# Scores of a windowed attention: from one full-array matmul per time block to two 64-row matmuls into two PSUM banks

## What was changed

The queries of one block now hold all 128 rows four times (`QD[:, t, g, :]`), copy g masked to a head pair in each 64-row half; the keys are held in two copies instead of four, even and odd heads. A block is two matmuls of 64 rows and 96 columns, one from each half of the array, into two banks. A call of `scores` covers four blocks and two banks (p = 0..3), and three banks still serve, in the order of `BANK`. The scores of pair p wait for the exponential of step 2p-2. The copies of Q run over 128 partitions with a scale; those of K are two a tile instead of four. The rows of the V weights and bias are reordered to match, and the zero fill of `QD` is gone.

```diff
 ...
-            for h in range(Q4):
-                rows = slice(TB * h, TB * h + TB)
-                i = act.activation(a0.QD[rows, 0, :, h, :], pA[rows, :].rearrange("p (t c) -> p t c", t=NT),
-                                   ACT.Identity, bias=a0.bias[rows, 0:1])
+            for g in range(Q4):
+                i = act.activation(a0.QD[:, 0, :, g, :], pA[:, :].rearrange("p (t c) -> p t c", t=NT),
+                                   ACT.Identity, bias=a0.qb[:, g:g + 1], scale=a0.qmask[:, g:g + 1])
 ...
+BANK = (0, 1, 2, 0, 2, 1, 0, 2)
 ...
-        pM = [pb(f"pM{n}", [P, 2, R4, W0]) for n in range(NBM)]
+        pM = [pb(f"pM{n}", [P, R4, 2, W0]) for n in range(NBM)]
 ...
-            def scores(it, a, m):
-                if m >= NBM:
-                    pe.wait_ge(exped, NM * it + m - NBM + 1)
-                elif not first(it, 1):
-                    pe.wait_ge(exped, NM * it - (NM - 1 - m) % NBM)
-                p = pM[m % NBM]
-                for i in range(2):
-                    t = 2 * m + i
-                    pe.matmul(p[:, i, :, :], QD[:, a, t, :, :].rearrange("p n t -> p (n t)"),
-                              KM[:, a, :, TB * t:TB * t + W0], start=(i == 0), stop=False, skip_group_check=True)
-                pe.matmul(p[:, :, :, :].rearrange("p i r c -> p (i r c)"), sh.identb[:, :],
-                          mask[:, :, :].rearrange("p a c -> p (a c)"), start=False, stop=False,
-                          skip_group_check=True).then_inc(scored, 1)
+            def scores(it, a, p):
+                if not (first(it, 1) and p == 0):
+                    pe.wait_ge(exped, NM * it + 2 * p - 1)
+                for i in range(R4):
+                    t = R4 * p + i
+                    for h in range(2):
+                        rows = slice(64 * h, 64 * h + 64)
+                        pe.matmul(pM[BANK[2 * p + h]][:, i, :, :], QD[rows, a, t, :, :].rearrange("p n t -> p (n t)"),
+                                  KM[rows, a, :, TB * t:TB * t + W0], start=(i == 0), stop=False, skip_group_check=True)
+                for h in range(2):
+                    pe.matmul(pM[BANK[2 * p + h]][:, :, :, :].rearrange("p i r c -> p (i r c)"), sh.identb[:, :],
+                              mask[:, :, :].rearrange("p a c -> p (a c)"), start=False, stop=False,
+                              skip_group_check=True).then_inc(scored, 1)
 ...
-                        scores(it, a, m)
+                        if m % 2 == 0:
+                            scores(it, a, m // 2)
                         if m:
                             lower(it, m - 1)
 ...
-                dst = E[:, :, :].rearrange("p r (t c) -> p t r c", t=NT)[:, 2 * m:2 * m + 2, :, 0:W0]
-                act.activation(dst, pM[m % NBM][:, :, :, :], ACT.Exp, scale=HD0 ** -0.5).then_inc(exped, 1)
+                p, h = m // 2, m % 2
+                dst = E[:, :, :].rearrange("p r (t c) -> p t r c", t=NT)[:, R4 * p:R4 * p + R4, 2 * h:2 * h + 2, 0:W0]
+                act.activation(dst, pM[BANK[m]][:, :, :, :], ACT.Exp, scale=HD0 ** -0.5).then_inc(exped, 1)
 ...
-                        for r in rs:
-                            i = act.activation(KM[:, s, r, LEFT:LEFT + D], pP[:, :], ACT.Identity, bias=kb[:, r:r + 1], scale=rmask[:, r:r + 1])
-                        if rs[-1] == R4 - 1:
+                        i = act.activation(KM[:, s, v, LEFT:LEFT + D], pP[:, :], ACT.Identity, bias=kb[:, v:v + 1], scale=kmask[:, v:v + 1])
+                        if v == 1:
                             i.then_inc(KM_ready, 1)
 ...
-                copy_k((0, 1))
+                copy_k(0)
                 early_sums(1)
                 soft(5)
-                copy_k((2, 3))
+                copy_k(1)
 ...
```

More of the change, by code:

```diff
@@ L162, in _ @@
                 pool.dma_start(gates_row[0:1, 4 + n:5 + n], io[g].rearrange("(a n) -> a n", a=1)).then_inc(small_loaded, 16)
-            pool.memset(a0.QD[:, :, :, :, :], 0.0).then_inc(a0.padded, 1)
             pool.memset(a0.KM[:, :, :, 0:LEFT], 0.0).then_inc(a0.padded, 1)
@@ L205, in _ @@
             act.activation(sh.tanh_g[:, :], gates_in[:, :], ACT.Tanh).then_inc(gates, 1)
-            act.wait_ge(a0.padded, 5)
+            act.wait_ge(a0.padded, 4)
             act.wait_ge(a0.q_done, 1)
-            for h in range(Q4):
-                rows = slice(TB * h, TB * h + TB)
-                i = act.activation(a0.QD[rows, 0, :, h, :], pA[rows, :].rearrange("p (t c) -> p t c", t=NT),
-                                   ACT.Identity, bias=a0.bias[rows, 0:1])
+            for g in range(Q4):
+                i = act.activation(a0.QD[:, 0, :, g, :], pA[:, :].rearrange("p (t c) -> p t c", t=NT),
+                                   ACT.Identity, bias=a0.qb[:, g:g + 1], scale=a0.qmask[:, g:g + 1])
             i.then_inc(a0.QD_ready, 1)
@@ L215, in _ @@
             act.wait_ge(a0.k_done, 1)
-            for r in range(R4):
-                i = act.activation(a0.KM[:, 0, r, LEFT:LEFT + D], pA[:, :], ACT.Identity, bias=a0.kb[:, r:r + 1], scale=a0.rmask[:, r:r + 1])
+            for v in range(2):
+                i = act.activation(a0.KM[:, 0, v, LEFT:LEFT + D], pA[:, :], ACT.Identity, bias=a0.kb[:, v:v + 1], scale=a0.kmask[:, v:v + 1])
             i.then_inc(a0.KM_ready, 1)
@@ L327, in _ @@
             dve.wait_ge(a0.w_turned, 1)
-            dve.tensor_copy(a0.wT[:, :, :].rearrange("p w n -> p (w n)"), pA[:, :]).then_inc(a0.w_ready, 1)
+            dve.tensor_copy(a0.wT[:, 0:2, :].rearrange("p w n -> p (w n)"), pA[:, 0:2 * P])
+            dve.tensor_copy(a0.wT[:, 2, :].rearrange("p (g h x) -> p h g x", g=Q4, h=BPT),
+                            pA[:, 2 * P:3 * P].rearrange("p (h g x) -> p h g x", g=Q4, h=BPT))
+            dve.tensor_copy(a0.wT[:, 3, :], pA[:, 3 * P:4 * P]).then_inc(a0.w_ready, 1)
             dve.wait_ge(spread, 1)
-            dve.tensor_scalar(a0.kb[:, :], a0.rmask[:, :], a0.bias[:, 1:2], None, ALU.mult)
+            dve.tensor_scalar(a0.kb[:, :], a0.kmask[:, :], a0.bias[:, 1:2], None, ALU.mult)
             dve.wait_ge(constants, 1)
@@ L473, in __init__ @@
         self.wnat, self.bias, self.bias_row = sb("wnat", [P, 4, P]), sb("bias", [P, 4]), sb("bias_row", [4, P])
-        self.QD, self.KM, self.v = sb("QD", [P, 2, NT, Q4, TB]), sb("KM", [P, 2, R4, KPAD]), sb("v", [P, KPAD])
+        self.QD, self.KM, self.v = sb("QD", [P, 2, NT, Q4, TB]), sb("KM", [P, 2, 2, KPAD]), sb("v", [P, KPAD])
         self.wsort, self.wT = sb("wsort", [P, P]), sb("wT", [P, 4, P])
-        self.gbo, self.kb = sb("gbo", [P, 1]), sb("kb", [P, R4])
+        self.gbo, self.kb, self.qb = sb("gbo", [P, 1]), sb("kb", [P, 2]), sb("qb", [P, Q4])
         self.ctx, self.xn = sb("ctx", [P, 2, D]), sb("xn", [P, 2, D])
@@ L480, in __init__ @@
         self.quad, self.identR = sb("quad", [P, P]), sb("identR", [P, P], F32R)
-        self.rmask = sb("rmask", [P, R4])
+        self.rmask, self.kmask, self.qmask = sb("rmask", [P, R4]), sb("kmask", [P, 2]), sb("qmask", [P, Q4])
         self.zeroed, self.loaded, self.step = sem("zeroed"), sem("loaded"), sem("const_step")
@@ L495, in load @@
             for b in range(BPT):
-                eng.dma_start(self.bias_row[w:w + 1, S * b:S * b + S], io["L0_xattn_b" + name[1]].rearrange("(a p) -> a p", a=1)).then_inc(self.loaded, 16)
+                src = io["L0_xattn_b" + name[1]]
+                if w == 2:
+                    dst = self.bias_row[w:w + 1, :].rearrange("a (g h x) -> a h g x", g=Q4, h=BPT)[:, b, :, :]
+                    src = src.rearrange("(a g x) -> a g x", a=1, g=Q4)
+                else:
+                    dst, src = self.bias_row[w:w + 1, S * b:S * b + S], src.rearrange("(a p) -> a p", a=1)
+                eng.dma_start(dst, src).then_inc(self.loaded, 16)
     def build(self, pool):
@@ L500, in build @@
         st.mark(pool.memset(self.win[:, :], 0.0))
+        st.mark(pool.memset(self.qmask[:, :], 1.0))
         st.done(pool.memset(self.rmask[:, :], 1.0))
@@ L513, in build @@
             keep(self.rmask[rows, :], HD0 - 1, [[HD0, R4]], -1, 0.0)
+            keep(self.qmask[rows, :], TB * (n % 2), [[-2 * HD0, Q4]], 1, 0.0)
+            keep(self.qmask[rows, :], 2 * HD0 - 1 - TB * (n % 2), [[2 * HD0, Q4]], -1, 0.0)
+        st.done(pool.tensor_tensor(self.kmask[:, :], self.rmask[:, 0:2], self.rmask[:, 2:4], ALU.add))
         self.steps = st.n
@@ L524, in sort @@
             rows = slice(S * b, S * b + S)
-            for n in range(2):
-                src = self.wnat[rows, 3, S * b + TB * n:S * b + TB * n + TB].rearrange("p (r d) -> p r d", r=R4)
-                dst = self.wsort[rows, :].rearrange("p (r n d) -> p r n d", r=R4, n=Q4)[:, :, 2 * b + n, :]
+            for v in range(2):
+                src = self.wnat[rows, 3, S * b:S * b + S].rearrange("p (g v d) -> p g v d", g=Q4, v=2)[:, :, v, :]
+                dst = self.wsort[rows, :].rearrange("p (r g d) -> p r g d", r=R4, g=Q4)[:, 2 * b + v, :, :]
                 i = dve.tensor_copy(dst, src)
@@ L530, in sort @@
```

(19 more changed lines are left out.)

## The computation

```python
q = _pointwise(Wq, bq, x)                       # x: layer norm of the input, 32 batches x 64 channels x 512 times
k = _pointwise(Wk, bk, cond); v = _pointwise(Wv, bv, cond)
k = pad(k, (8, 7)); v = pad(v, (8, 7))          # WINDOW = 16, HEADS = 8, 8 channels per head
idx = arange(T)[:, None] + arange(16)[None, :]
dots = einsum('bhdt,bhdtw->bhtw', qh, k[:, :, idx]) * 8 ** -0.5
out = einsum('bhtw,bhdtw->bhdt', softmax(dots, -1), v[:, :, idx])
return _pointwise(Wo, bo, out)
```

## The kernel as it stood

| what | before |
|---|---|
| time, median of 3 runs | 894.55 us (893.3 to 896.3) |
| profiled execution | 896.9 us, span 895.1 us |
| busy share of the span | TensorE matmul 89%, VectorE 81%, ScalarE 66% |
| stretch 180 to 220 us (first attention) | of 40 us: TensorE matmul 39.39, VectorE 33.46, ScalarE 31.42 busy; granted clock 1.00 |
| waits in 140 to 340 us, TensorE | for the key copies before the V projection 3.3 us in all, for maxima 1.4 us; none over 0.2 us for the exponential |
| a tile in the steady state | 18.07 us (the same scores start at 200.17 and 218.24 us) |

### One profiled run, no edit

One profiled execution on the slowest core, in us unless ns is written; L12 is line 12 of the kernel. 1 busy time (PEld: TensorE's weight loads), 2 busy tenths in 40 slices (PEclk: granted clock), 3 DMA queues, 4 the chain that ended last, 5 costly groups with the idle time before them and its releaser, 6 DMA issues. The chain is left out here.

```text
span 895.1 us, 17718 instructions
## 1 busy us (share of the span) xinstructions
PE 792.5 (89%) x6416; PEld 582.7 (65%) x6416; DVE 727.2 (81%) x1423; ACT 587.2 (66%) x1149; POOL 108.9 (12%) x121
## 2 busy tenths in 40 slices
PE   0458999999999997599999867999999999969997
PEld 0246777777777675355565546877878778748876
DVE  6957688788888878779999878998888889856678
ACT  1766787878787878497888735576676666754320
POOL 5013422342224222000000020000000000000000
PEclk9869999999999998699999979999999999987999
DMA  8800000000000000340000052000000000000004
GB/s 309 284 13 12 13 20 19 12 12 12 23 12 12 12 1 2 92 54 1 0 0 0 1 95 57 24 12 14 22 12 23 12 12 12 1 1 1 1 4 184
DMA packets 20176, 31.45 MB, mean 35 GB/s; under 512 B 5217, under 2 KB 6369, under 8 KB 20129
## 3 DMA queue, kind: packets, MB, share of 16 engines
q1 hardware_dynamic: 19632, 30.76, 11.8%
q10 hardware_dynamic: 336, 0.07, 0.0%
q0 software_dynamic: 160, 0.00, 0.0%
HBM read 26.63 MB, written 4.19 MB: 34 GB/s over the span
## 5 line engine op out<-in xcount | busy, mean ns | idle before, releaser
L793 DVE TENSOR_REDUCE a_nmax<-a_pM 128x8 fp32r<-128x384 f32 x128 | 69.4, 543 | 58.8 <-PE a_pM L609 58.6
L607 PE MATMUL a_pM<-a_KM,a_QD 128*128 128x192 f32 x512 | 115.2, 348 | 1.8 <-PEq L92 1.1
L594 POOL TENSOR_TENSOR a_VM<-a_vT,ones 32x544 f32<-32x544 f32 x64 | 87.1, 1361 | 191.2 <-PE a_pY L632 125.2
L632 PEld LDWEIGHTS a_pY<-a_ET,a_VM 128*64 128x64 f32 x2176 | 73.8, 140 | 49.3 <-issue 46.0
L607 PEld LDWEIGHTS a_pM<-a_KM,a_QD 128*128 128x128 f32 x512 | 83.1, 192 | 16.1 <-issue 9.5
L683 ACT ACTIVATE a_E<-a_pM 128x384 f32<-128x384 f32 x128 | 62.9, 492 | 40.3 <-PE a_pM L616 39.3
L632 PE MATMUL a_pY<-a_ET,a_VM 128*64 128x48 f32 (+2 forms) x2176 | 86.8, 227 | 2.2 <-ACT a_yraw L708 2.2
L801 DVE STREAM_TRANSPOSE a_ET<-a_E 128x1024 f32<-128x1024 f32 x64 | 78.2, 1222 | 1.2 <-ACT a_E L683 1.2
L1245 PE MATMUL a_pX<-a_xT,f0w 128*128 128x128 f32 x512 | 65.8, 284 | 0.8 <-DVE a_xT L1407 0.8
L1245 PEld LDWEIGHTS a_pX<-a_xT,f0w 128*128 128x128 f32 x512 | 62.8, 200 | 1.5 <-DVE a_xT L1407 1.2
L616 PE MATMUL a_pM<-a_nmax,a_identR 128*128 128x384 f32 x128 | 59.1, 462 | 3.3 <-DVE a_nmax L793 3.3
(11 more groups left out here) (326 smaller groups left out, 1750.1 us busy)
## 6 DMA issues: line engine op xcount, KB each, us to landing
a_ctx<-in_ctx SPq DMA_DIRECT2D x32, 256.0 KB
x<-in_x SPq DMA_DIRECT2D x4, 1024.0 KB, 9.6
out<-x SPq DMA_DIRECT2D x16, 256.0 KB, 2.0
w_raw_down<-in_L_ffn_w_down SPq DMA_DIRECT2D x4, 688.0 KB, 13.6
w_raw_gate<-in_L_ffn_w_gate SPq DMA_DIRECT2D x2, 1280.0 KB, 15.8
w_raw_up<-in_L_ffn_w_up SPq DMA_DIRECT2D x2, 1280.0 KB, 15.2
f0w<-in_L_ffn_codes SPq DMA_DIRECT2D x4, 512.0 KB, 9.2
a_wq_in<-in_L_xattn_Wq SPq DMA_DIRECT2D x1, 1024.0 KB, 5.5
```

Of the source, the lines that this page charges most:

```text
L594: pool.tensor_tensor(VM[rows, a, :, :, 0, n, :], vT[rows, :, :, :], ones, ALU.mult).then_inc(spread, 1)
L607: pe.matmul(p[:, i, :, :], QD[:, a, t, :, :].rearrange("p n t -> p (n t)"), KM[:, a, :, TB * t:TB * t + W0], start=(i == 0), stop=False, s ...
L632: mm = pe.matmul(pY[a][r // 2][rows, lo:hi], VM[:, a, j, r, :, :, :].rearrange("p e n d -> p (e n d)"), ET[:, r, at:at + hi - lo], start=( ...
L793: dve.tensor_reduce(nmax[:, m, :], pM[m % NBM][:, :, :, :].rearrange("p i r c -> p (i r) c"), AX.X, ALU.max, negate=True).then_inc(maxed, 1)
```

## A guess before measuring

TensorE was taken to bound the first attention; 1.6 us saved and some 2.2 us of waits gave net +0.6 us a tile, about +10 us over 16 tiles, less perhaps 1 us at start-up: 903 us, range 880 to 930.

## On the chip

New time over old: 1.0082, so slower.

With the change the kernel takes 901.86 us (median of 6 runs, 900.27 to 906.87) against 895.16 us before (6 runs): ratio 1.0082, 95% interval 1.0058 to 1.0105. It is slower by about 7 us. The profiled execution's span went from 895.1 to 899.8 us.

The account below looks back on a forecast made before the run.

Parts of the forecast that it names:

- The wait: TensorE before the second pair's scores, waiting for the exponential behind ScalarE's Q copies: 1.25 us a tile.
- The scores of four blocks: Score matmuls on TensorE: 1.5 us for four blocks before, 1.1 us as 16 records of 64 rows.
- The upper bound: Score matmuls paced by weight loads, 91 ns each in the second attention: 1.4 us or more for a pair of banks.
- The net: Whole tile of the first attention: saved score time against added waits, +0.6 us a tile, about +10 us over 16 tiles.
- The saving: Stream time of the scores on TensorE: 1.6 us less a tile.
- The added waits: New waiting in the tile from writing two of three banks at once: some 2.2 us more a tile.
- The 0.5 us that was counted for the V projection: V projection waiting behind the later key copy: 0.5 us more a tile.
- the 0.3 us for the third and fourth pair: Scores of the third and fourth pair waiting for exponentials: 0.3 us in all a tile.
- The 0.2 us for the scaled Q copies: Q copies, now with a scale: 0.2 us of added wait a tile.
- The start-up: Start of the kernel: loses a fill and two key copies, perhaps 1 us saved.
- The way to the other side: Halves streaming fully in parallel with hidden loads: 0.7 us a pair, 3.2 us saved a tile against 2.2, about 879 us.

## Afterwards

### Why the prediction was right

**The verdict and its main cause.** It foresaw some 9 us more, 903 us; the kernel became 7 us slower (901.86 against 895.16 us). The step that decides, a saving in the scores outweighed by new waits, is what the runs showed; that the number came so close is in part luck, since both terms were too large. The main cause is one new wait a tile: 64-row matmuls write two of three PSUM banks at once, so the second pair's scores wait for the exponential of step 0, and that exponential stands behind two Q copies on ScalarE. TensorE stands still for 1.24 us there in each tile of the steady state. With that exponential moved ahead of the Q copies (and the denominator copies and the first Y copy put back by a step) the wait is gone, a tile falls from 18.38 to 17.45 us, and the kernel takes 889.4 us, less than before the change (ratio 0.9931). The order itself is no gain: the same move in the kernel before made it 913.9 us.

**The wait, 1.25 us predicted.** It came out at 1.24 us, from the chain read in the trace of before: projection, two copies, exponential, about 3.0 us, against what TensorE has to do meanwhile, 1.76 us. In the trace after, the chain takes 3.02 us from the start of the projection to the scores (209.47 to 212.49), and TensorE fills 1.78 us of it. Such a wait could be added up ahead, because the two Q copies stand before this exponential in ScalarE's program.

**The scores of four blocks, 1.5 to 1.1 us predicted.** They took 1.07 us. The 1.1 us was chosen between what streaming alone would cost, 0.7 us (98 ns x 96/256 x 16 records gives 0.59), and what the loads would, 1.4 us, and no row decided where; that it came within 0.03 us is luck. The upper bound took 91 ns a load from the second attention; loads of the same 64x128 took 61 ns each here (0.97 us for 16), so 91 ns was not the price of a load alone. With 48 instead of 96 streamed columns the same 16 records still took 1.03 us, with 64 instead of 128 loaded columns 0.81 us: the loads are nearer to setting the pace than the columns, and a half-height matmul loads as many columns as a full one (64x128 and 128x128 in the traces). That is the likely reason why twice the parallelism gave 1.4 times the speed (1.5/1.07); the run with 64 loaded columns also wrote half as many rows, so it does not isolate the loads. Issued half after half, without overlap, the records took 1.59 us, and the kernel 941.3 us. The Trainium skill, "TensorEngine Tiling (Array Packing)", Key Properties, says that different tiles of the array can load weights and multiply in parallel; the 1.59 against 1.07 us agrees. The Trainium skill, "TensorEngine Tiling (Array Packing)", Theoretical Speedup, gives up to 2x for a contraction of 64 rows or fewer; the 1.4 stays below that.

**The net, +0.6 us a tile predicted.** It was +0.31 us, the difference of two terms that were both too large. The saving was put at 1.6 us a tile; TensorE's busy time over one whole tile fell by 0.97 us (17.77 to 16.80). The scores alone gave 1.53 us, read from start to start over a tile (5.81 to 4.28 us; two of the eight steps before took 0.65 and not 0.75 us). The masks took 0.57 us back: from a mask to what follows it, a tile spends 0.94 us instead of 0.37, as two mask matmuls now follow each other behind the halves, and the prediction had no term for that. In one pair: from the start of the scores to the next subtraction two steps took 2 x 0.78 us before (210.97 to 211.75), a pair takes 1.27 us now (212.49 to 213.76), 0.29 us less and not 0.43.

The added waits were put at 2.2 us; TensorE's idle time rose by 1.28 us (0.30 to 1.58), nearly all of it the one wait. The 0.5 us that was counted for the V projection behind the later key copy did not come: its wait is 0.3 us a tile, as before. With full-array matmuls and four key copies in the same schedule it was 0.96 us, so the two key copies fewer, put mostly off the path, may be what kept it short; no run separates that. Of the 0.3 us for the third and fourth pair, the trace shows none for the third and 0.18 us (on the weight loads) for the fourth. The 0.2 us for the scaled Q copies is not seen apart: two of them took 1.45 us instead of 1.37, inside the wait of 1.24.

**What the schedule costs without the halves.** Full-array matmuls put into the same pairs and banks took 932.5 us (a tile 20.20 us): the schedule alone loses 2.1 us a tile against 18.07, the halves and the two key copies fewer return 1.8 us.

**The start-up, 1 us saved predicted.** The first scores start 1.9 us earlier. That fewer fills and copies did it was not isolated. Behind the last scores the kernel lost another 1.8 us (the last scores start 3.4 us later, the last value product 5.2 us), for which the prediction had no term and which no run took apart.

**The way to the other side, 879 us.** It needed a pair at 0.7 us; the halves took 1.07. The way below the old time that was found is the order of ScalarE, 889.4 us.

### What to carry to other kernels

When matmuls are regrouped to fill more banks at once, count the free banks that remain: each one fewer brings TensorE a step nearer to the engine that frees them, and the work that stands ahead of that release on its engine decides the result. Before splitting a matmul by rows, look at the weight loads: they are as wide as before and twice as many, and here the scores gained 1.4x and not 2x. Count the matmuls behind the regrouped ones too: two masks in a row took back a third of what the scores gave. And a change of order is judged together with what it serves: one move took 12.5 us from the one kernel and added 18 to the other.

### What the runs showed of the hardware

Matmuls of 64 rows from the two halves of the array overlapped when they were issued in turn, and not when all of one half went ahead of the other: 16 records of 96 columns took 1.07 us in turn and 1.59 us half after half, where the same scores as 8 full-array records took 1.5 us.

Less work made TensorE slower: with 48 columns in the score matmuls its granted clock, 1.00 with 96 columns from 100 to 340 us and with the same wait of 1.24 us, fell to 0.50 (1.2 GHz) behind that wait in eight of twelve tiles, from 207 to 210 us in one of them. The other four kept 1.00 and took 18.22 us against 18.38; what decided between the tiles is not shown. In the tile with 207 to 210 us, the part from the second pair's scores to the third's took 5.60 us (205.29 to 210.89) against 4.08 (212.49 to 216.57), and the kernel 920.8 us against 901.9.
